# Biases as a row of the contraction, x scaled by one engine, and new work lists in a two-layer vision tower

### Which function is being tuned?

```python
h = conv_patches(x) + conv_b + pos                     # 768 -> 192 per patch
h = ln(h + attn0(h))        # 12 heads, (1 + A + A*A/2) / row sum, with b_proj
y = h + mha(ln(h) * g + b)  # 12 heads, softmax, with out_b
y = y + gelu(y @ mlp_w1 + mlp_b1) @ mlp_w2 + mlp_b2
xm = ln(y) * g + b          # top 2 of 4 experts, all four are computed
h = ln(h + y + sum(comb[e] * (gelu(xm @ w1[e] + b1[e]) @ w2[e] + b2[e])))
h = ln(h + single_head_attn(h))                        # with bv
# last block: images 0..7 plain; images 8..15 as a weighted sum of three branches
a = attn(ln(h) * g + b);  a_small = sum(gumbel[i] * masked_attn(192 / (i + 1) channels))
x = h + a
m_small = sum(gumbel[i] * masked(gelu(masked(ln(x) * g + b) @ fc1 + b1) @ fc2 + b2))
out = ln(h + x + m)
```

### What was edited?

- The four output projections get their bias as a 97th row of the weights, against a row of ones under `KT`; GpSimd's additions of biases to H (stages A0 to A3) go, and VectorE adds H itself.
- In the last MLP the branch weight no longer scales the hidden activations but the second product, at its eviction.
- The first block's convolution runs over the contraction in chunks (`CHUNKS`) of x and of the weights, all three tiles in each. The position and bias rows are added in a piece of their own ("cp"), and half of the lower part of `qkv0` moves from GpSimd to VectorE ("ql").
- A normalised x is scaled as a whole by ScalarE alone; VectorE copies the upper part from it and subtracts.
- All four lists and `IDLE` are new.

```diff
+CHUNKS = [(0, 1), (1, 2), (2, 4), (4, 6)]
...
 IDLE = {
-    ("k", 0, 0): 6, ("T", 0, 1, 0): 3, ("T", 0, 1, 3): 3, ("k", 1, 0): 2, ("O", 0, 1): 2, ("x", 1, 1): 1,
-    ("v", 1, 0, 0): 1, ("v", 1, 0, 1): 1, ("s", "M", 0): 1, ("x", 3, 0): 1, ("gate", 0): 3, ("x", 3, 1): 7,
-    ("gate", 1): 1, ("s2", 0): 1, ("z2", 0): 2, ("s2", 1): 5, ("v", 3, 0, 0): 1, ("v", 3, 0, 1): 2, ("v", 3, 1, 0): 4,
-    ("v", 3, 1, 1): 1, ("x", 6, 0): 2, ("W", 3, 1, 1): 5, ("O", 3, 1): 1, ("p", 3, 1): 4, ("h", "F", 1, 0): 3,
-    ("h", "V1", 1, 0): 1, ("h", "V1", 1, 1): 2,
+    ("k", 0, 0): 7, ("T", 0, 1, 2): 2, ("W", 1, 0, 0): 1, ("h", "M", 0, 0): 1, ("x", 2, 1): 1, ("x", 3, 0): 9,
+    ("gate", 0): 1, ("gate", 1): 1, ("s2", 0): 3, ("z2", 0): 2, ("x", 4, 1): 1, ("k", 3, 0): 3, ("t2", 1): 1,
+    ("x", 5, 1): 2, ("T", 3, 0, 2): 2, ("T", 3, 1, 0): 1, ("v", 3, 1, 1): 1, ("T", 3, 1, 3): 2, ("W", 3, 1, 2): 2,
+    ("h", "V1", 1, 1): 2, ("h", "V2", 1, 1): 1, ("s", "V1", 1): 1,
 }
...
# TensorE, output projection
-                        last = mm(g[:, t, :], OT[:, k, at:at + TILE], w[:, k, 0:DIM], start=(k == 0), stop=(k == 1))
+                        n = HALF + 1 - k
+                        last = mm(g[:, t, :], with_ones[0:n, k, at:at + TILE], w[0:n, k, 0:DIM], start=(k == 0), stop=(k == 1))
...
# TensorE, convolution of block 0
+                    for i, (lo, hi) in enumerate(CHUNKS):
+                        pe.wait_ge(loaded[f"conv_w{i}"], 16)
+                        pe.wait_ge(loaded[f"x0_{i}"], 16)
+                        for k in range(lo, hi):
+                            for t in range(BTILES):
+                                last = mm(g[:, t, :], xp0_sb[:, k, t * TILE:(t + 1) * TILE], conv_sb[:, k, :],
+                                          start=(k == 0 and t != 1), stop=(k == PATCH_K - 1 and t != 0))
...
# ScalarE, x
+                if k in GAINS:
+                    gain, shift = GAINS[k][b]
                     for a in range(2):
-                        gain, shift = GAINS[k][b]
...
+                        A(whole[:, a, :], g[:, a, :], ACT.Identity, bias=gcol(shift, a), scale=gcol(gain, a)).then_inc(xs_whole, 1)
+                    return
...
# VectorE, x
-                    for a in (1, 0):
-                        if a == 0:
-                            dve.wait_ge(xs_hi, 2 * i + 1)
-                        v.tensor_scalar(whole[:, a, :], g[:, a, :], gcol(gain, a), gcol(shift, a), ALU.mult,
-                                        ALU.add).then_inc(xs_sum, 1)
...
+                for a, rows in ((0, slice(0, 128)), (1, slice(REST, 128))):
+                    if k in GAINS:
+                        dve.wait_ge(xs_whole, 2 * SCALED_X.index((k, b)) + a + 1)
+                        link(v.tensor_copy(upper[rows, a, :], whole[rows, a, :]))
...
+                    v.tensor_tensor(lower if a == 0 else upper[0:REST, 1, :], src[rows, a, :], upper[rows, a, :].bitcast(F32),
+                                    ALU.subtract).then_inc(xs_lo, 1)
...
# VectorE, projection and branches
-                ins = v.tensor_tensor(Y[:, first:first + 2, :], g[:, 0:2, :], RB[:, first:first + 2, :], ALU.add)
+                ins = v.tensor_tensor(Y[:, first:first + 2, :], g[:, 0:2, :], H[:, first:first + 2, :], ALU.add)
...
-                    j = BRANCH[rnd, b]
-                    v.scalar_tensor_tensor(out=lo, in0=tmp, scalar=gum[:, j:j + 1], in1=hi.bitcast(F32), op0=ALU.mult,
-                                           op1=ALU.subtract).then_inc(hid_lo, 1)
...
+                    j = BRANCH[rnd, b]
+                    return v.scalar_tensor_tensor(out=dst, in0=ps, scalar=gum[0:TILE, j:j + 1], in1=rest, op0=ALU.mult,
+                                                  op1=ALU.add)
...
# GpSimd
-                if stage == "A0":
-                    pool.wait_ge(loaded["brows"], 16)
-                    wait_emptied(pool, ("c", b))
-                    ins = add(H, row("A0_bp", TILE, BTILES))
...
-                    g.tensor_tensor(lo, qkv_sb[0][:], hi.bitcast(F32), ALU.subtract).then_inc(qs_lo, 2)
+                    g.tensor_tensor(lo[:, 0, :], qkv_sb[0][:, 0, :], hi[:, 0, :].bitcast(F32), ALU.subtract).then_inc(qs_lo, 1)
```

More of the change, by code:

```diff
@@ L50 @@
 HCOLS = ["M", "E0", "E1", "E2", "E3", "F"]
-BROWS = ["conv_b", "A0_bp", "A1_bp", "mlp_b2", "A2_bv", "A3_bp", "fc2_b"]
+BROWS = ["conv_b", "mlp_b2", "fc2_b"]
 GATE_AT = len(BROWS) * DIM
@@ L178 @@
 SPLIT_X = [p[1:] for p in ORDER if p[0] == "x" and p[1] != X_OF[2]]
-BOTH_X = [x for x in SPLIT_X if x[0] in (1, 3, 5, 6)]
+SCALED_X = [x for x in SPLIT_X if x[0] in (1, 3, 5, 6)]
+PLAIN_X = [x for x in SPLIT_X if x[0] in (0, 2)]
 SPLIT_A = [0, 1, 3]
@@ L228 @@
 HIDDEN_NO, SECOND_NO, VALUES_NO = _numbered("h"), _numbered("s"), _numbered("v")
+READS_FIRST = {}
+for _p in ORDER:
+    if _p[0] in ("k", "q", "vt"):
+        READS_FIRST.setdefault(_p[1:], _p[0])
 NORMS = {"a": 2, "ln2": 1, "b": 1, "c": 2, "n2": 1, "d": 1}
@@ L259, with tower @@
 SECOND_BANKS["s", "V1", 1] = 0
-RESIDUAL_AT = {("vt", 0, 0): ("A0", 0), ("c", 1): ("A0", 1)}
+RESIDUAL_AT = {}
 for _b in range(2):
-    RESIDUAL_AT[("nh", "a", _b)] = ("A1", _b)
     RESIDUAL_AT[("p", 1, _b)] = ("M", _b)
     RESIDUAL_AT[("n", "ln2", _b)] = ("E", _b)
-    RESIDUAL_AT[("n", "b", _b)] = ("A2", _b)
-    RESIDUAL_AT[("nh", "c", _b)] = ("A3", _b)
     RESIDUAL_AT[("n", "n2", _b)] = ("F", _b)
 RESIDUAL_NO = {RESIDUAL_AT[p]: i for i, p in enumerate([p for p in POOL_ORDER if p in RESIDUAL_AT])}
-def tower(nc, x, conv_w, pos, qkv0, proj0, inw, outw, mw1, mw2, ew1, ew2, eb2, gw, qkv2, proj2, qkv3, proj3,
+def tower(nc, x0, x1, conv_w, pos, qkv0, proj0, inw, outw, mw1, mw2, ew1, ew2, eb2, gw, qkv2, proj2, qkv3, proj3,
           fw1, fw2, cols, gcols, hcols, brows, const, out):
@@ L284, in tower @@
         qkv_sb = {a: qkv_at[a % 2] for a in range(4)}
-        proj_sb = {a: sb(f"proj{a}_sb", [HALF, 2, DIM]) for a in range(4)}
-        proj3s_sb = sb("proj3s_sb", [HALF, 2, DIM])
+        proj_sb = {a: sb(f"proj{a}_sb", [HALF + 1, 2, DIM]) for a in range(4)}
+        proj3s_sb = sb("proj3s_sb", [HALF + 1, 2, DIM])
         raw = [sb("raw_w1", [128, 2, HIDDEN]), sb("raw_w2", [128, HK, DIM])]
@@ L304, in tower @@
         gsum = sb("gsum", [128, 3])
-        gscale = sb("gscale", [HALF, 1])
+        gscale = sb("gscale", [HALF + 1, 1])
         idle = sb("idle", [128, 1])
-        browss = sb("browss", [128, 2, DIM])
+        browss = sb("browss", [128, DIM])
         keys = sb("keys", [128, 2 * IMAGES * HHEADS * SEQ])
         xp_sb = keys[:, 0:PATCH_K * TOKENS].rearrange("p (b t k m) -> p b t k m", b=2, t=BTILES, k=PATCH_K)
+        xp0_sb = keys[:, 0:PATCH_K * BLOCK].rearrange("p (k m) -> p k m", k=PATCH_K)
         KB = keys[0:HALF, :].rearrange("p (a t h m) -> p a t h m", a=2, t=2 * BPAIRS, h=HHEADS)
@@ L321, in tower @@
         QT = sb("QT", [HALF, 2, TOKENS])
-        KT = sb("KT", [HALF, 2, TOKENS])
+        with_ones = sb("KT", [HALF + 1, 2, TOKENS])
+        KT = with_ones[0:HALF]
         OT = KT
@@ L390, in row @@
             return brows_sb[0:parts, i * DIM:(i + 1) * DIM].unsqueeze(1).broadcast_to([parts, n, DIM])
-        LOADS = [f"x{t}" for t in range(BTILES + 1)] + ["conv_w0", "conv_w1", "conv_b", "pos0", "pos1", "ident", "brows", "const", "cols", "gcols", "qkv0", "qkv1", "qkv2",
+        LOADS = [f"{n}{i}" for n in ("x0_", "conv_w") for i in range(len(CHUNKS))] + ["x1", "conv_b", "pos0", "pos1", "ident", "brows", "const", "cols", "gcols", "qkv0", "qkv1", "qkv2",
                  "qkv3", "proj0", "proj1", "proj2", "proj3", "hcols", "gw", "eb2"]
@@ L401, in tower @@
         warm_set = sem("warm_set")
+        bias_row = sem("row_of_ones_set")
         kb_dve = sem("keys_spread_dve")
@@ L420, in tower @@
         qs_hi, qs_lo = sem("qkv_hi"), sem("qkv_lo")
-        xs_sum = sem("x_unsplit")
+        xs_whole = sem("x_unsplit")
         hid_hi, hid_lo = sem("hid_hi"), sem("hid_lo")
@@ L443, in wait_emptied @@
             if turn[0] == "x" and turn[1:] in SPLIT_X:
-                i = SPLIT_X.index(turn[1:])
-                eng.wait_ge(xs_hi, 2 * (i + 1))
-                if turn[1:] in BOTH_X:
-                    eng.wait_ge(xs_sum, 2 * (BOTH_X.index(turn[1:]) + 1))
-                else:
-                    eng.wait_ge(xs_lo, 2 * (i + 1))
+                if turn[1:] in SCALED_X:
+                    eng.wait_ge(xs_whole, 2 * (SCALED_X.index(turn[1:]) + 1))
+                else:
+                    eng.wait_ge(xs_hi, 2 * (PLAIN_X.index(turn[1:]) + 1))
+                    eng.wait_ge(xs_lo, 2 * (SPLIT_X.index(turn[1:]) + 1))
                 return
@@ L493, in load_raw @@
                 sp.dma_start(raw[i % 2][:], src).then_inc(raw_loaded[i % 2], 16)
-            for t in range(BTILES):
-                load(f"x{t}", xp_sb[:, 0, t, :, :], x[:, 0, t, :, :])
+            for i, (lo, hi) in enumerate(CHUNKS):
+                load(f"x0_{i}", xp0_sb[:, lo:hi, :], x0[:, lo:hi, :])
             load("qkv0", qkv_sb[0][:], qkv0)
```

(190 more changed lines are left out.)

### Where does the old version spend its time?

The page is one execution under the profiler, slowest core; times in us unless marked ns, Lnnn a source line. Parts: engine busy times, 40 slices in busy tenths (PEclk is TensorE's granted clock), DMA queues, the critical chain, the costliest instruction groups (busy, mean ns, idle before and its releaser), DMA issues.

```text
span 303.1 us, 6662 instructions
## 1 busy us (share of the span) xinstructions
PE 284.0 (94%) x2668; PEld 255.6 (84%) x2668; DVE 209.9 (69%) x474; ACT 167.8 (55%) x332; POOL 65.5 (22%) x69
## 2 busy tenths in 40 slices
PE   8799999989999999999999999989998999999991
PEld 5797987868788889999999999788887878898991
DVE  2594568788867495893624836748897998476985
ACT  1367874347877367374857550841476548716420
POOL 0365802150230210400000000304116045010401
PEclk9999999988999999999999999999999999999997
DMA  6990003000301103114030402202000000000001
GB/s 208 363 333 1 2 3 107 0 0 2 117 34 45 63 1 94 66 16 168 2 104 12 137 37 80 58 4 58 2 0 2 0 2 1 2 2 0 2 26 32
DMA packets 6926, 16.59 MB, mean 55 GB/s; under 512 B 1165, under 2 KB 3889, under 8 KB 6897
## 3 DMA queue, kind: packets, MB, share of 16 engines
q1 hardware_dynamic: 5840, 15.05, 15.3%
q10 hardware_dynamic: 1056, 1.13, 1.4%
HBM read 15.29 MB, written 0.88 MB: 53 GB/s over the span
## 4 chain that ended last, share of the span: by engine, by line
PE 75%; DVE 13%; issue 5%; ACT 5%; POOL 1%; POOLq 0%; DVEq 0%; ACTq 0%
PE R L555 7%; PE R L556 6%; PE R L557 6%; PE G L562 5%; PE G L566 4%; PE G L564 4%; PE G L563 4%; PE G L565 4%; PE R L714 4%; PE R L680 4%; PE G L650 4%; PE G L630 3%; PE G L662 2%; PE G L544 2%; PE R L695 2%
## 5 line engine op out<-in xcount | busy, mean ns | idle before, releaser
L1015 ACT ACTIVATE hid_tmp<-G,hcols_sb 128x288 f32<-128x288 f32 x84 | 37.1, 494 | 33.6 <-PE G L566 25.1
L555 PE MATMUL R<-w_parts,hid_hi 128*96 128x192 f32 x216 | 54.7, 253 | 0.1
L556 PE MATMUL R<-w_parts,hid_hi 128*96 128x192 f32 x216 | 54.4, 252 | 0.0
L557 PE MATMUL R<-w_parts,hid_lo 128*96 128x192 f32 x216 | 54.3, 252 | 0.0
L1525 POOL TENSOR_TENSOR rs<-shifted_var,mhalf 96x2 f32<-96x2 f32 (+2 forms) x24 | 17.6, 733 | 149.0 <-DVE shifted_var L1143 148.9
L1296 DVE TENSOR_TENSOR hid_lo<-hid_tmp,hid_hi 128x576 fp32r<-128x576 f32 x33 | 25.1, 771 | 16.8 <-ACT hid_hi L1027 16.8
L555 PEld LDWEIGHTS R<-w_parts,hid_hi 128*96 128x96 f32 x216 | 34.8, 161 | 0.7 <-issue 0.7
L557 PEld LDWEIGHTS R<-w_parts,hid_lo 128*96 128x96 f32 x216 | 34.9, 162 | 0.0
L556 PEld LDWEIGHTS R<-w_parts,hid_hi 128*96 128x96 f32 x216 | 34.9, 162 | 0.0
L1027 ACT ACTIVATE hid_hi<-hid_tmp 128x576 fp32r<-128x576 f32 x33 | 22.6, 685 | 3.1 <-PE R L557 2.1
L1302 DVE TENSOR_TENSOR w_parts<-raw_w,w_parts 128x768 fp32r<-128x768 f32 (+1 forms) x24 | 19.8, 851 | 5.9 <-ACT w_parts L1044 5.8
(11 more groups left out here) (181 smaller groups left out, 716.7 us busy)
## 6 DMA issues: line engine op xcount, KB each, us to landing
raw_w<-in_ew SPq DMA_DIRECT2D x4, 768.0 KB, 4.3
raw_w<-in_ew SPq DMA_DIRECT2D x4, 576.0 KB, 4.6
keys<-in_x SPq DMA_DIRECT2D x3, 288.0 KB, 5.2
keys<-in_x SPq DMA_DIRECT2D x1, 864.0 KB, 10.5
raw_w<-in_mw SPq DMA_DIRECT2D x1, 768.0 KB, 14.8
raw_w<-in_fw SPq DMA_DIRECT2D x1, 768.0 KB, 4.7
brows_sb<-in_brows SPq DMA_DIRECT2D x1, 675.5 KB, 12.3
values<-in_conv_w ACTq DMA_DIRECT2D x2, 288.0 KB, 4.6
```

Of the source, the lines that this page charges most:

```text
L555: mm(o, w[0], m[0], start=start, stop=False)
L556: mm(o, w[0], m[1], start=False, stop=False)
L557: return mm(o, w[1], m[0], start=False, stop=stop)
L1015: out_of(turn, A(tmp[:, u, :], gbanks(turn, 128, BLOCK)[:, u, :], ACT.Gelu, bias=hcols_sb[:, bias, 2 * i + u:2 * i + u + 1]))
```

### How long did it take before?

| | before |
| --- | --- |
| median of three runs | 304.72 us |
| profiled execution | 304.99 us, span 303.1 us, mean granted clock 0.987 |
| TensorE products busy | 284.0 us (94%) |
| VectorE busy | 209.9 us (69%) |
| ScalarE busy | 167.8 us (55%) |
| GpSimd busy | 65.5 us (22%) |

### What was predicted before the run?

TensorE was taken to bound the kernel, busy 284.0 of 303.1 us. Savings of 0.8 us at the start and 3 us of filler gave about 3.8 us, from 304.7 to 301.0 us, within 296.5 and 305.5.

### Faster or slower?

Change in run time: +1.8%.

The kernel became slower: 310.25 us (309.76 to 311.34, four runs) against 304.92 us before, ratio 1.018 with a 95% interval of 1.0145 to 1.0215. The profiled execution took 311.34 us, its span is 309.5 us, and the mean granted clock fell from 0.987 to 0.975.

A forecast was written before the change was run, and what follows sets the result against it.

The forecast's parts named there:

- The bias row adds no columns and takes additions off GpSimd.: Projections: the bias row adds no columns and takes eight 96x576 additions off GpSimd, 1.66 us each for seven.
- Position rows added early save 0.8 us at the start.: Start: the 0.76 us position addition stands bare between convolution and H addition; done early, it saves about 0.8 us.
- The chunks save little, since the convolution takes 5.87 us in either order.: First convolution: it follows the warm-up without a gap, 5.87 us of products in either order, so chunks save little.
- 19 fewer idle products free 6.1 us, and half turns back into waits.: TensorE's list: idle products fall from 66 to 47, 19 x 0.32 = 6.1 us; about half returns as waits, leaving 3.
- ScalarE alone scales x, VectorE copies from SBUF.: Scaling x: ScalarE alone frees the bank, without VectorE's 576 ns whole; given as a reason that some waits have gone.
- The strongest way to the other side: waits laid bare, and the clock falling with them, about 307 us.: TensorE: waits stay bare; two more low-clock stretches and the returned 6.1 us give about 307 us; slower overall 0.14.

### Why was the prediction wrong?

The forecast was a gain of 3.8 us, to 301.0 us; measured were 310.25 us against 304.92 us before, a loss of 5.3 us. **The main cause is the shape of the loads of the projection weights.** A bias appended as a 97th row makes a load that the trace shows at 25 GB/s with the sixteen DMA engines busy for 0.06 in the mean, instead of 300 GB/s and more. The first MLP weight, queued behind two such loads, lands at 32.3 us instead of about 21 us, and engines that split it early in their lists wait, and TensorE with them. Put into the old kernel alone, unused, the 97th row raised the time from 304.56 to 316.55 us; in the new kernel, loading the same 97 rows as 96 and 1 lowered it from 310.25 to 303.25 us.

The rule that predicts this stands in the Trainium skill, "DMA: Bandwidth & Descriptors", section "Why a DMA increments its semaphore by 16 and not by 1": the number of engines is the largest one up to 16 that divides the slowest dimension of both sides, so 96 partitions use 16 and 97 use one. The trace agrees, with its share of 0.06.

Point by point:

- *The bias row adds no columns and takes additions off GpSimd.* Here the prediction failed: it put the cost of loading that row at nothing. The sentence is true of TensorE (a product of the projection takes 326 ns before and after) and of GpSimd (65.5 us busy before, 50.5 us after), but the row's way into the chip was not looked at. It cost one wait of 4.9 us and then TensorE at half clock, 3.15 us more in the windows from 35 to 45 us.
- *Position rows added early save 0.8 us at the start.* Wrong in sign. The position addition now waits for its rows until 14.85 us, where it started at 11.58 us before, and TensorE's wait for the first H grew from 1.9 to 4.7 us. The 97-row loads are not the reason: in the old kernel with such loads the addition started at 11.5 us, and in the new kernel with these loads untouched and only the weight casts moved, at 13.45 us. With 96 + 1 rows it started at 13.16 us, with halves of x besides at 12.90 us. So at least 1.3 us of lateness stand in every run of the new kernel, and their cause was not isolated; up to 1.4 us more in the one traced execution of the change stay unexplained too. For the start as a whole: even with the loads in 96 + 1 rows the first turn of H began at 16.18 us instead of 13.26 us, and behind it the clock stood at 0.72 and 0.94 from 15 to 25 us, 1.7 us: about 4.6 us lost where 0.8 us were to be saved.
- *The chunks save little, since the convolution takes 5.87 us in either order.* Too kind. The convolution ended at 11.4 us before and at 12.6 us after. With 96 + 1 rows in place, going from four pieces to two lowered the time from 303.25 to 300.36 us, of which the trace explains about 1 us by an earlier first turn.
- *19 fewer idle products free 6.1 us, and half turns back into waits.* Right in direction; the size cannot be told apart from the rest. Behind 50 us the idle products fell by 5.2 us (18.65 to 13.48 us), over the whole span by 4.5 us (21.04 to 16.52 us). With the loads in 96 + 1 rows, the part from the second block's turn to the end of the span took 272.1 us (301.3 less 29.16) against 276.9 us before, 4.8 us less, although 1.3 us of projection had been moved behind that turn: about 6 us came out at the end, not 3. But 1.7 us of them are a stretch at clock 0.66 in the old kernel (65 to 70 us) that stands at 1.00 in the new one, and how the rest divides between less filler and the other changes was not isolated.
- *ScalarE alone scales x, VectorE copies from SBUF.* As forecast, the bank is free sooner, but only a little: from the end of a turn to the last read of its bank the traces show 1.25 us before and 1.10 us after (medians of eight turns), about 1.2 us in all eight. VectorE's 576 ns for the scaled whole are replaced by copies of 308 ns. What this gave in the time was not tried alone.
- *The strongest way to the other side: waits laid bare, and the clock falling with them, about 307 us.* The clock did fall, and the time was worse than that. But the waits came from a slow load in the first 36 us, not from the missing filler.

With the loads in 96 + 1 rows alone the kernel takes 303.25 us, 1.3 us less than before; only with x and the convolution weights in halves as well does it take 300.36 us, 4.2 us less. That this lies near the forecast does not confirm the forecast's sum: the start, which was to save 0.8 us, costs time, and the part behind it gives more than was counted. The change as made buried the gain under a start that is 8.9 us later at the second block's turn, with less work done by then, and that runs at half clock behind it.

With the loads left slow and the two weight casts moved behind the first attention pairs, the time was 304.75 us. That shows the other half of the cause: a slow load costs mainly what stands behind it in a list. With the loads mended instead it was 303.25 us; the 1.5 us between the two were not taken apart.

### What carries over to other kernels?

When a change adds a row to an operand, look at the load as well as at the product: count the partitions of both sides of the DMA, and keep the odd row in a load of its own. A stretch of the DMA view near one sixteenth of the full rate, with a busy share of 0.06, was the sign of such a load here. In fixed in-order lists, work that waits on a transfer belongs behind what the critical engine needs next; moving it alone was worth 5.5 us here.

### What did the runs show that was not expected?

- A load of 145.5 KB at one sixteenth of the rate delays the loads behind it: the 768 KB weight behind two such loads landed 17.26 us after its issue (14.8 us before). The larger part of its delay is that its issue was late, at 15.05 us instead of 6.35 us, because the issue of the load ahead of it took 7.04 us on the queue's engine, where the ten ahead of that one took 0.35 to 1.8 us. Before, the longest issue up to the same weight took 0.72 us. The chain that ended with this weight, after the change (start us, length us, what):

```profile
7.96 7.04 SPq L490
15.01 0.04 issue
15.05 17.26 DMA raw_w<-in_mw
```

  The other two runs with 97-row loads had such an issue ahead of this weight too, of 6.58 us with the casts moved and of 9.85 us in the old kernel; with 96 + 1 rows the longest took 1.16 us. What holds the issue up is not shown.
- The wait itself was about three fifths of what the trace adds up to, 4.9 us of 4.9 + 3.15. After 4.9 us without products TensorE stood at clock 0.50 in the next 5 us although it was busy for 4.90 of them; in the old kernel with the 97-row loads, after 8.2 us, the clock was at 0.50 and 0.60 for 10 us of full work.
- The idle products that fill a wait do not always hold the clock: the seven ahead of the first keys came behind a wait of 4.7 us and six short transposes, and ran at 0.50, 0.42 us a record instead of 0.275 us (from 18 to 20 us, with TensorE busy throughout).
